# Gathering sorted rows by plain loads and TensorE transposes in a fused attention and mixture-of-experts layer

### What is the reference?

```python
xn = layernorm(x)                                   # x: [8, 2048, 1024]
q, k = rotary(xn @ Wq.T), rotary(xn @ Wk.T)         # 16 heads of 64
attn = softmax(causal(q @ k.T * 64 ** -0.5)) @ (xn @ Wv.T)
gates, experts = top2_of_8(xn @ Wg.T)               # softmax over the two chosen
for e in range(8):                                  # W1, W2: [8, 2730, 1024]; W3: [8, 1024, 2730]
    y_e = (silu(xn @ W1[e].T) * (xn @ W2[e].T)) @ W3[e].T
out = x + attn @ Wo.T + sum_e(gates_e * y_e)
```

### What does the change do?

1. The eight transposing DMAs are replaced by 39 plain loads of 128 sorted rows into 8 buffers `xgr`. TensorE transposes each block into PSUM (8 transposes of 128x128), two blocks between successive output projections, and ScalarE copies it into `xgT`.
2. The stores of `res_d` and the reloads of `x` move from ScalarE's queue to SyncE's.
3. Eight W3 casts that were issued right after the first QK projection, and two of the second half, are issued earlier: four once x is loaded, six between the scatters.
4. `hid_d` is laid out by 512 slots, `[quad, partition, chunk, slot]`, so that one partition's share of a quad load is one run of memory (up to 6 KB instead of up to six runs of 1 KB); each store of a group now writes two runs of 1 KB per partition instead of one of 2 KB.

```diff
-NC_EARLY = 8
+NC_LN = 4
-           (0, 0, 0, 0, 0, 2, 1, 2, 2, 1, 1, 1, 1, 1, 0, 0))
+           (0, 0, 0, 0, 0, 1, 1, 1, 2, 1, 1, 1, 1, 1, 0, 0))
...
-    hid_d = dt("hid_d", [HCH, 128, SLOTS], BF16).ap()
+    hid_d = dt("hid_d", [NQUAD, 128, HCH, 512], BF16).ap()
...
+        xgr = [at(f"xgr{i}", [128, D], BF16, 112640 + i * 2048) for i in range(8)]
...
                 e.dma_start(hv[:, 0:c1 - c0, 0:w],
-                            hid_d[c0:c1, :, q * 512:q * 512 + w].rearrange("c p t -> p c t")
+                            hid_d[q, :, c0:c1, 0:w]
                             ).then_inc(d_hq[n_quad % 3], 16)
...
-            for r in range(8):
-                e.dma_start_transpose(xgT_ks[:, :, r * 624:(r + 1) * 624],
-                                      xg[r * 624:(r + 1) * 624, :]).then_inc(d_xgT[r], 16)
+            def load_rows(j):
+                if j >= 8:
+                    e.wait_ge(p_xg, j - 7)
+                e.dma_start(xgr[j % 8][:], xg[j * 128:(j + 1) * 128, :]).then_inc(d_xgr[j % 8], 16)
+            for j in range(8):
+                load_rows(j)
+            for b in range(NB):
+                for j in range(8 + b * 2, min(10 + b * 2, NBLK)):
+                    load_rows(j)
+                e.wait_ge(v_wo, 2 * (b + 1))
+                e.dma_start(res_d[b * 128:(b + 1) * 128, :], rs[b % 2][:]).then_inc(d_res[b % 2], 16)
+                if b + 4 < NB:
+                    e.dma_start(xw[b % 4][:],
+                                x_in[(b + 4) * 128:(b + 5) * 128, :]).then_inc(d_xw[b % 4], 16)
...
-                    e.dma_start(hid_d[c, :, gi * 1024:gi * 1024 + w],
-                                hst[g % 2][:, 0:w]).then_inc(d_hst[g % 2], 16)
+                    e.dma_start(hid_d[2 * gi:2 * gi + 2, :, c, :].rearrange("q p t -> p q t"),
+                                hst[g % 2][:].rearrange("p (q t) -> p q t", q=2)).then_inc(d_hst[g % 2], 16)
...
+            e.wait_ge(d_x[3], 16 * 4)
+            for _ in range(NC_LN):
+                cast_w3(m)
+                m += 1
...
                 e.wait_ge(d_scat, 16 * 2 * (b + 1))
+                if b >= 3 and b % 2 == 1 and b < 15:
+                    cast_w3(m)
+                    m += 1
...
-                    for _ in range(NC_EARLY):
-                        cast_w3(m)
-                        m += 1
...
+            def turn_rows(j):
+                e.wait_ge(d_xgr[j % 8], 16 * (j // 8 + 1))
+                if j >= 2:
+                    e.wait_ge(a_xg, j - 1)
+                tp = pp[:, (6 + j % 2) * 512:(7 + j % 2) * 512].bitcast(BF16)
+                for k in range(KC):
+                    r = e.transpose(tp[:, k * 128:(k + 1) * 128], xgr[j % 8][:, k * 128:(k + 1) * 128], i128b[:])
+                r.then_inc(p_xg, 1)
...
                 if b > 0:
+                    turn_rows(b * 2 - 2)
+                    turn_rows(b * 2 - 1)
                     rows_out(b - 1)
+            turn_rows(NB * 2 - 2)
+            turn_rows(NB * 2 - 1)
             rows_out(NB - 1)
+            for j in range(NB * 2, NBLK):
+                turn_rows(j)
...
-            def rows_done(b):
-                e.wait_ge(v_wo, 2 * (b + 1))
-                e.dma_start(res_d[b * 128:(b + 1) * 128, :], rs[b % 2][:]).then_inc(d_res[b % 2], 16)
...
+            def turned_rows(j):
+                e.wait_ge(p_xg, j + 1)
+                tp = pp[:, (6 + j % 2) * 512:(7 + j % 2) * 512].bitcast(BF16)
+                e.copy(xgT_ks[:, :, j * 128:(j + 1) * 128],
+                       tp.rearrange("p (k t) -> p k t", k=KC)).then_inc(a_xg, 1)
```

More of the change, by code:

```diff
@@ L183, in build_nc @@
         d_wo, d_zero, d_scat = sem("d_wo"), sem("d_zero"), sem("d_scat")
-        d_xgT = [sem(f"d_xgT{r}") for r in range(8)]
+        d_xgr = [sem(f"d_xgr{r}") for r in range(8)]
         d_mr, d_mw, d_qz = (sem("d_mr0"), sem("d_mr1")), sem("d_mw"), sem("d_qz")
@@ L209, in build_nc @@
         a_qt, a_v, a_ex, a_aot = sem("a_qt"), sem("a_v"), sem("a_ex"), sem("a_aot")
+        p_xg, a_xg = sem("p_xg"), sem("a_xg")
         p_aot, p_wo, v_wo = sem("p_aot"), sem("p_wo"), sem("v_wo")
@@ L278, in _ @@
                     g = c * NGRP + gi
-                    w = min(1024, SLOTS - gi * 1024)
                     e.wait_ge(a_ev, g + 1)
-                    e.dma_start(hid_d[c, :, gi * 1024:gi * 1024 + w],
-                                hst[g % 2][:, 0:w]).then_inc(d_hst[g % 2], 16)
+                    e.dma_start(hid_d[2 * gi:2 * gi + 2, :, c, :].rearrange("q p t -> p q t"),
+                                hst[g % 2][:].rearrange("p (q t) -> p q t", q=2)).then_inc(d_hst[g % 2], 16)
                 if c == 10:
@@ L300, in _ @@
             e.wait_ge(p_tp, NPAIRS)
-            for r in range(8):
-                e.wait_ge(d_xgT[r], 16)
             for n_quad in range(1, 8 * NQUAD):
@@ L318, in _, with cast_w3 @@
         def _(e):
+            def cast_w3(m):
+                h, c = m // HCH, m % HCH
+                gh = sum(c >= c1 for _, c1 in HG)
+                e.dma_start(w3_b[h, c], w3_l[h, c]).then_inc(d_cv[h * 4 + gh], 16)
             e.memset(zt[:], 0.0).then_inc(g_zero, 1)
@@ L324, in _ @@
                             wqk_l[0, :, i * 2048:(i + 1) * 2048]).then_inc(d_wqk, 16)
+            m = 0
+            e.wait_ge(d_x[3], 16 * 4)
+            for _ in range(NC_LN):
+                cast_w3(m)
+                m += 1
             e.wait_ge(v_xn, NB)
@@ L346, in _ @@
                         e.dma_start(wv[k][:], wv_l[:, k * 1024:(k + 1) * 1024]).then_inc(d_wv, 16)
[L348 to L353, removed]
             for half in range(2):
@@ L383, in _ @@
             e.wait_ge(p_wo, 2 * NB)
+            e.wait_ge(p_xg, NBLK)
             for c in range(1, HCH):
@@ L639, in _ @@
                     if c == 0:
-                        e.wait_ge(d_xgT[((i + 1) * 128 - 1) // 624], 16)
+                        e.wait_ge(a_xg, i + 1)
                     v = e.snap(reg_e[i], min_val=0, max_val=1792)
@@ L738, in _ @@
                             n2 += 1
-            def rows_done(b):
-                e.wait_ge(v_wo, 2 * (b + 1))
-                e.dma_start(res_d[b * 128:(b + 1) * 128, :], rs[b % 2][:]).then_inc(d_res[b % 2], 16)
-                if b + 4 < NB:
-                    e.dma_start(xw[b % 4][:],
-                                x_in[(b + 4) * 128:(b + 5) * 128, :]).then_inc(d_xw[b % 4], 16)
+            def turned_rows(j):
[3 more added lines that the diff above has]
+                       tp.rearrange("p (k t) -> p k t", k=KC)).then_inc(a_xg, 1)
             for b in range(NB):
@@ L753, in _ @@
                 if b > 0:
-                    rows_done(b - 1)
-            rows_done(NB - 1)
+                    turned_rows(b * 2 - 2)
+                    turned_rows(b * 2 - 1)
+            for j in range(NB * 2 - 2, NBLK):
+                turned_rows(j)
             def evict(g):
```

### Where does the old version spend its time?

One profiled execution on the slowest core, in us unless ns is written; L12 is line 12 of the kernel. 1 busy time (PEld: TensorE's weight loads), 2 busy tenths in 40 slices (PEclk: granted clock), 3 DMA queues, 4 the chain that ended last, 5 costly groups with the idle time before them and its releaser, 6 DMA issues.

```text
span 2373.6 us, 43269 instructions; the slowest of 8 cores (2343.3 to 2373.6 us)
## 1 busy us (share of the span) xinstructions
PE 1978.9 (83%) x17056; PEld 1409.6 (59%) x17056; DVE 1034.5 (44%) x1972; ACT 698.2 (29%) x1326; POOL 243.3 (10%) x350
## 2 busy tenths in 40 slices
PE   3989758989879965589799999999999998677880
PEld 3944326774347842379699998999997443233330
DVE  4465179856899711112122222222222455344554
ACT  1423116983249930123233333333332000000000
POOL 0044000000010000001001101011010000011005
PEclk7579879999999987799899999999999999888995
DMA  9243932579535699987878787687784578989798
GB/s 274 97 89 110 118 40 55 100 100 99 99 69 94 109 134 131 210 165 144 207 158 156 144 166 152 146 172 138 155 159 169 172 259 268 318 275 300 253 294 267
DMA packets 192902, 389.70 MB, mean 164 GB/s; under 512 B 53314, under 2 KB 112962, under 8 KB 185666
## 3 DMA queue, kind: packets, MB, share of 16 engines
q0 software_dynamic: 38880, 172.09, 41.8%
q1 hardware_dynamic: 125380, 127.28, 21.2%
q10 hardware_dynamic: 28448, 87.57, 11.2%
HBM read 439.41 MB, written 130.22 MB: 240 GB/s over the span
## 4 chain that ended last, share of the span: by engine, by line
PE 59%; DMA 18%; DVE 11%; SPq 8%; issue 3%; POOL 2%; ACT 1%; DVEq 0%; POOLq 0%; ACTq 0%
PE pp L646 29%; PE pp L676 9%; DMA hq<-hid_d 7%; SPq L273 7%; DVE cmx L972 7%; PE pp L472 5%; PE pp L551 3%; DMA hid_d<-hst 3%; PE pp L512 2%; PE pp L490 2%; PE pp L538 2%; DMA mr_d<-mrow 2%; PE pp L628 2%; DMA yb<-y_d,slots 2%; PE pp L418 2%
## 5 line engine op out<-in xcount | busy, mean ns | idle before, releaser
L646 PE MATMUL pp<-w,xgT 128*128 x6864 | 802.3, 274 | 4.2 <-DVE rs L1030 2.5
L646 PEld LDWEIGHTS pp<-w,xgT 128*128 128x128 bf16 x6864 | 655.2, 98 | 75.6 <-issue 5.2
L676 PE MATMUL pp<-w,hq 128*128 x1716 | 396.5, 393 | 87.0 <-DMA hq<-hid_d 68.0
L1040 DVE TENSOR_TENSOR hid<-sil,pp 128x256 bf16<-128x256 f32 (+1 forms) x440 | 181.8, 414 | 648.4 <-ACT sil L772 648.4
L972 DVE TENSOR_REDUCE cmx<-pp 128x1 f32<-128x512 f32 (+3 forms) x640 | 347.5, 600 | 113.8 <-PE pp L515 83.2
L737 ACT ACTIVATE pt<-pp 128x512 bf16<-128x512 f32 (+3 forms) x640 | 304.7, 535 | 197.1 <-PE pp L554 132.1
L676 PEld LDWEIGHTS pp<-w,hq 128*128 128x128 bf16 x1716 | 170.1, 101 | 313.1 <-issue 131.1
L772 ACT ACTIVATE sil<-pp 128x256 f32<-128x256 f32 (+1 forms) x440 | 166.4, 379 | 527.4 <-PE pp L646 526.5
L512 PE MATMUL pp<-ka,qa 128*128 128x512 bf16 (+3 forms) x640 | 228.2, 366 | 68.0 <-DVE cmx L972 32.2
L551 PE MATMUL pp<-qa,ka 128*128 128x128 bf16 x2176 | 223.8, 223 | 15.5 <-DMA qa<-mr_d 14.0
L1066 DVE TENSOR_TENSOR yac<-yac,pp 128x512 f32<-128x512 f32 x234 | 158.7, 686 | 143.7 <-PE pp L676 143.7
(11 more groups left out here) (109 smaller groups left out, 1238.2 us busy)
## 6 DMA issues: line engine op xcount, KB each, us to landing
w<-w_l POOLq DMA_DIRECT2D x176, 512.0 KB, 16.6
w_b<-w_l POOLq DMA_DIRECT2D x44, 1024.0 KB, 14.7
w<-w_b ACTq DMA_DIRECT2D x34, 1024.0 KB
hq<-hid_d SPq DMA_DIRECT2D x36, 768.0 KB, 9.0
hq<-hid_d SPq DMA_DIRECT2D x36, 640.0 KB, 9.3
hid_d<-hst SPq DMA_DIRECT2D x88, 256.0 KB, 4.6
y_d<-yac ACTq DMA_DIRECT2D x18, 1024.0 KB, 13.7
w<-w_b SPq DMA_DIRECT2D x10, 1024.0 KB
```

The lines of the kernel that those rows point to most:

```text
L646: r = e.matmul(pp[:, po:po + 256], xgT[:, k * SLOTS + i * 128:k * SLOTS + (i + 1) * 128], w12[c % 2][k][:, bass.ds(v, 256)], start=k == 0, ...
L676: r = e.matmul(pp[:, bank * 512:(bank + 1) * 512], hq[n_quad % 3][:, ho:ho + 128], w3[s % 2][c][:, bass.ds(v, 512)], start=c == 0, stop=c ...
L1040: e.tensor_tensor(hid[n % 4][:].rearrange("p (j s) -> p j s", j=2)[:, 0:w, :], sil[n % 2][:].rearrange("p (j s) -> p j s", j=2)[:, 0:w, :] ...
```

### What were the times without the change?

| what | value |
|---|---|
| time, median of 3 runs | 2399.43 us (2397.05 to 2401.59) |
| the profiled execution: its time, span of its slowest core | 2375.42 us, 2373.6 us |
| PE busy | 1978.9 us (83%) |
| 140 to 275 us (QK and V projections): PE busy, clock, DMA | 129.0 us, 0.99, 117 GB/s |
| 850 to 1000 us (output projection): PE busy, clock, DMA | 81.8 us, 0.76, 161 GB/s |
| 1480 to 1832 us (first feed-forward stage): PE busy, clock, DMA | 350.3 us, 1.00, 152 GB/s |
| 1832 to 2083 us (second stage, first part): PE busy, clock, DMA | 209.9 us, 0.94, 256 GB/s |
| 2083 to 2373 us (second stage, rest, and end): PE busy, clock, DMA | 186.3 us, 0.85, 280 GB/s |
| cast of one piece of W3 (1 MB written), issue to landing, median | 14.7 us |
| scatters of rows to `xg`: first and last start | 135.5 us, 221.1 us |
| load of one activation quad, 768 KB, issue to landing, median | 9.0 us |
| loads and stores of the queue q1 (SyncE's): packets, bytes | 125380, 127.28 MB |

### What was predicted before the run?

TensorE was taken to bound the kernel, waiting for transfers in the output projection and second feed-forward stage. 2399 us less 42 (projection), 45 (second stage) and 5 (row-maximum trip) gave about 2307 us, range 2262 to 2362.

### Did it help?

New time over old: 0.9605, so faster.

The changed kernel takes 2301.18 us (median of 4 runs, 2294.28 to 2333.8), beside 2398.24 us for the kernel before in the same comparison: a ratio of 0.9605, 95% interval 0.955 to 0.966, so about 95 us less. The profiled execution of after has a span of 2292.4 us on its slowest core, against 2373.6 us.

The account below looks back on a forecast made before the run.

Parts of the forecast that it names:

- plain loads take the wait away: Output projection: without transposing loads TensorE's 62.8 us of idling behind the residual's stores goes, 145 us becoming about 105.
- The price of the new work: Output projection: 39 blocks of transposes add 25 us on PE; ScalarE's 39 copies of about 1 us fit beside the products.
- the first chunk no longer waits for the last transposes: After the output projection: a few us more gained, beside the 40 us of the projection itself.
- the second feed-forward stage gains 45 us: Second feed-forward stage: 35 us of the 68 us idle for activation quads, and 10 us for a steadier clock.
- the quads land sooner: Second feed-forward stage: loads in 6 KB runs get a larger share of the DMA engines, taking 35 us off 68.
- a steadier clock: Second feed-forward stage: 10 us less, beside the 35 us from the quads.
- waits stay where y fills the DMA: Second feed-forward stage: where the stores of y fill the DMA, the waits were to remain; no size given.
- the first row-maximum trip: Early casts gone, trips of 15.02 and 15.58 us shorten by some 10 us; casts delay hidden scatters; term 5 us.
- The strongest way to a slower kernel: Casts between scatters hold scores by 40 us, DMA still limits projection and quads: 2415 us; chance of slower 0.05.

### Why was the prediction right in its sum, and wrong in one term?

The main cause of the measured 95 us is that no transposing transfer runs beside the output projection any more; plain loads and TensorE transposes in their place are worth 59 us by themselves. In the kernel before, the packets of these transfers' queue took 85.2% of the DMA engines' time for 8.83 MB. The residual's 512 KB stores beside them took 18.2 us to land, VectorE waited 66.4 us for them with its two buffers, and TensorE 62.8 us behind it; the transfers themselves were not all issued before 1033 us, and the chain that ended last runs over them. Two runs show the cause. With plain loads and TensorE transposes alone, casts and layout as before, the kernel took 0.9752 of its time, and projection and first feed-forward stage 915 us instead of 976. With the transposing transfers left as they were and only issued after the projection, the stores landed in 3.1 us, TensorE's idle time there fell to 5.7 us, and the two stages took 943 us. So about 33 of the 61 us come from the end of the contention, the 42.9 us that TensorE then waits for the transfers already taken off; the other 28 us come from turning the rows under the projection instead of waiting for them behind it. That second share is read from the stages of single executions; the full change with held transfers in place of turned rows had a ratio of 0.964, which the full change's 0.9605 can't be told from. What is left of the 95 us is read from stages alone: some 11 us in attention from the moved casts and 13 us in the second feed-forward stage from the new layout.

Point by point:

- Forecast: plain loads take the wait away, and the projection goes from 145 to 105 us. Right in size and reason: 141 to 98 us on the median core. The price of the new work was also right: 25 us were forecast for the transposes, 21.8 us busy and 14.2 us of waiting before them were seen on the slowest core, and ScalarE's 39 copies of about 1.02 us ran beside the products. What the sum left out is the clock: the products took 59.4 us instead of 71.7, at a granted clock of 0.90 instead of 0.76. Of the levels of 1.2 and 2.4 GHz TensorE had the lower one for a part of the old stretch (the granted clock was 0.50 from 930 to 940 and from 970 to 980 us), where it stood idle in pieces of up to 16 us; in the new one it was 1.00 from 860 us on.
- Forecast: a few us more, since the first chunk no longer waits for the last transposes. Too small, 2 us in the sum: the first feed-forward stage became 12 us shorter in the full change and 16 us with plain loads and TensorE transposes alone. In the kernel before, SyncE's queue was still issuing transposing transfers until 1033 us, and the first activation store stood behind them; TensorE was busy for 32.3 of the 40 us from 1000 us on, and after the change it is never idle there.
- Forecast: the second feed-forward stage gains 45 us, 35 because the quads land sooner and 10 from a steadier clock. This is the step that failed, a term that was mis-sized: the second stage gave 13 us, not 45. The first half of it was right, and more than right: TensorE's wait for quads fell by 48 us on the slowest cores compared, and from 59.9 to 20.6 us as the median of the cores. But the DMA engines are the limit where the first half of y is stored (their busy share was 1.00 from 1992 to 2072 us before and 1.01 from 1923 to 2023 us after), and what the quads got the others lost: on the slowest cores the stores of y landed after 19.2 us instead of 13.7, VectorE waited 27.4 us for them instead of 9.2, TensorE waited 38.5 us for VectorE instead of 14.3, and 13.4 us for W3 where there had been no such wait. With the layout alone the picture was the same (stage at 462 us), so nothing else in the change took the gain away. With the first half of y not stored, in the new layout, the stage took 432.6 us; that is the price of these stores, and how much of it the new layout caused is open. The steadier clock gave about 4 us and not 10: the products of the stage took 393.1 us instead of 397.0, as medians of the cores. The prediction had said that waits stay where y fills the DMA; it had not asked what the faster loads would displace there.
- Forecast: the first row-maximum trip, by which the first row maxima reach the transposed scores, gets shorter, the scatters pay, 5 us in all. The direction was right and the size about half: attention took some 10 us less in the executions with the moved casts than in those without, and from the first scores to the first transposed ones it took 17.4 us instead of 25.5 to 30.4 (medians of the cores). The time of the kernel with the casts alone (ratio 0.9993, 0.9951 to 1.0035) can't show 10 us either way.
- The strongest way to a slower kernel that was named: six casts of 14.7 us each between the scatters push the first scores back by 40 us. The six casts moved the last scatter by 35 us, from 221.1 to 255.7 us, which is under 6 us each, and the V projection ran until 272 us: the first scores stayed at 282 us.

So the sum was right, 92 us forecast for 95 measured, but that it came so close is luck: a gain that was 32 us too large met gains elsewhere that were some 19 us too small, and the stages of the profiled executions give only 77 of the 95 us.

The displacement fits what the Trainium skill says in "DMA: Bandwidth & Descriptors", section "Queues, rings and completion order": each DMA engine takes turns between its queues packet by packet, and finishes a whole packet before it turns to the next queue. The trace agrees as far as it goes: from 1832 to 2083 us before, the quads' queue moved 31.49 MB in 32080 packets at 42.0% of the engines' time; from 1763 to 2000 us after it moved 30.74 MB in 8768 packets at 39.8%. With 3.6 times the bytes in a packet the quads landed sooner and the neighbours later, while the engines' time for the quads fell only by about a tenth (from 42.0% of 251 us to 39.8% of 237 us). No run here separates this turn-taking from other reasons for the displacement.

### What carries over to other kernels?

A transfer sets the pace of those beside it, whether or not anything waits for it itself: look, in the stretch, at the share of the DMA engines' time that each queue's packets take against the bytes that it moves, and try first to issue the costly transfer elsewhere, since one added wait gave here 33 of the 61 us that the rewrite gave in these two stages. When a load is made faster in a stretch where the DMA engines are full, list the transfers beside it and who waits for them before counting its wait as won. And a part worth 10 us in a kernel of 2400 us is read from its stage on all cores, in several kernels with and without it, because the time doesn't show it.

### What did the runs show of the hardware?

A transposing transfer is much costlier beside others than alone. The eight transfers of 1.28 MB each held SyncE's queue for a median of 21.1 us each beside the residual's traffic, and for 6.5 us when they were issued behind it, with 31.9 us for the first, which ran beside weight loads; a 512 KB store beside them took 18.2 us to land and 3.1 us without them, on the same queue. 1.28 MB in 6.5 us are 197 GB/s, and from 945 to 985 us, with next to nothing beside them, the engines moved 201 GB/s. The Trainium skill ("DMA: Bandwidth & Descriptors", section "Latency and other measured facts") gives 261 GB/s, measured on one kernel, for transposing transfers with a non-contiguous middle dimension; this trace doesn't reach that.

The store that writes two runs of 1 KB per partition instead of one of 2 KB landed somewhat later: as the median over all 110 stores of a core it took 7.3 to 7.8 us on the eight cores before, 7.6 to 10.9 us with the layout alone and 8.1 to 10.9 us in the full change. With two buffers it stayed off the path: the first feed-forward stage was 2 to 4 us longer with the new layout than without it (837.8 against 835.5 us, and 823.3 against 819.5 us), which is within what the cores differ by.
